# A decoder layer's rotary embedding: halves swapped by DMA behind the sine product, weights loaded into their low part's home

## The edit

In steps 0 and 1 the rotary embedding stays as it was. From step 2 on VectorE makes both products from the PSUM bank, with the cosine into `q_rot` or `k_rot` and with the signed sine into the new `turned`; two DMA transfers of 64 partitions each then move its halves, exchanged, into `swap` (two of 64 KB for a key, two of 128 KB for a query), and GpSimd subtracts `swap` from the cosine product (the sign of the table is for the exchanged place, so the sum becomes a difference). ScalarE's two copies, GpSimd's product and VectorE's addition of these 14 steps are gone. GpSimd's operations keep the places that its sine products had in its order. The two-slot stage for weights is gone: every weight lands where its low part will be written, and the low part overwrites it. The transfers are in a new order: `wq1` before `x` of the later batches, `wo1` to `wo3` and the context between the swaps, the first expert chunk in three parts between the swaps of step 12, the second chunk with the middle ones after the last rotation.

```diff
--- before.py
+++ after.py
@@ -30,7 +30,7 @@
 CB = CI // P
 PART = CC * CI
 CHUNK_W = 2 * PART + CB * C
-STAGES = 2
+BY_SCALAR = 2
 EARLY_CHUNKS = 2
 MIDDLE_CHUNKS = 3
 END_CHUNKS = CHUNKS - EARLY_CHUNKS - MIDDLE_CHUNKS
...
@@ -167,9 +167,9 @@
         ctx = ExitStack()
-        stage = sb(ctx, "stage", [P, STAGES, 1024], F32)
         ctx_raw = sb(ctx, "ctx_raw", [P, B, CC * C], F32)
         ctx_tmp = sb(ctx, "ctx_tmp", [P, CC * C], F32)
+        turned = sb(ctx, "turned", [P, 3, 2 * T], F32)
         ctx.close()
         ctx = ExitStack()
         raw_early = sb(ctx, "raw_early", [P, EARLY_CHUNKS, CHUNK_W], F32)
@@ -179,6 +179,10 @@
         ctx = ExitStack()
         proj_hi = sb(ctx, "proj_hi", [P, len(PROJ), 1024], F32R)
+
+        plain = ExitStack()
+        proj_raw = sb(plain, "proj_raw", [P, len(PROJ), 1024], F32)
+        plain.close()
         proj_lo = sb(ctx, "proj_lo", [P, len(PROJ), 1024], F32R)
         ctx.close()
         high_early = sb(top, "high_early", [P, EARLY_CHUNKS, CHUNK_W], F32R)
@@ -191,6 +195,9 @@
         ctx = ExitStack()
         out_hi = sb(ctx, "out_hi", [P, len(OUTS), 1024], F32R)
+        plain = ExitStack()
+        out_raw = sb(plain, "out_raw", [P, len(OUTS), 1024], F32)
+        plain.close()
         out_lo = sb(ctx, "out_lo", [P, len(OUTS), 1024], F32R)
         cos_sb = sb(ctx, "cos_sb", [P, T], F32)
         sin_sb = sb(ctx, "sin_sb", [P, T], F32)
...
@@ -411,21 +423,33 @@
             @block.sync
             def _(sp):
                 def load_piece(name):
-                    n = piece_no[name]
-                    if split_no[name] >= STAGES:
-
-                        sp.wait_ge(weight_lo, split_no[name] - STAGES + 1)
                     src = {"q": wq_in, "k": wk_in, "v": wv_in, "o": wo_in}[name[1]]
                     src = src.rearrange("p g n -> g p n")[int(name[2]) if len(name) > 2 else 0]
-                    sp.dma_start(stage[:, split_no[name] % STAGES, :], src).then_inc(piece_loaded[n], 16)
+                    sp.dma_start(w_raw(name), src).then_inc(piece_loaded[piece_no[name]], 16)
                 def load_x(b):
                     sp.dma_start(x_res[:, TPB * b:TPB * (b + 1), :],
                                  x_in[:, TPB * b:TPB * (b + 1), :]).then_inc(x_loaded[b], 16)
+                def load_part(c, part):
+                    cols = part_cols[part]
+                    sp.dma_start(raw_chunk(c)[:, cols],
+                                 expert_in[:, c * CHUNK_W + cols.start:c * CHUNK_W + cols.stop]
+                                 ).then_inc(chunk_loaded[c], 16)
+
                 def load_chunk(c):
-                    sp.dma_start(raw_chunk(c), expert_in[:, c * CHUNK_W:(c + 1) * CHUNK_W]
-                                 ).then_inc(chunk_loaded[c], 16)
+                    for part in (GATE, UP, DOWN):
+                        load_part(c, part)
+
+                def swap_halves(unit):
+
+                    kind, which, t = unit
+                    j, n = (0, T) if kind == "K" else (1 + t, 2 * T)
+                    sp.wait_ge(proj_free, unit_no[unit] + 1)
+
+                    sp.wait_ge(rope_done, 3 * (which - 1) + j + 1)
+                    sp.dma_start(swap[0:P // 2, j, 0:n], turned[P // 2:P, j, 0:n]).then_inc(swapped[j], 16)
+                    sp.dma_start(swap[P // 2:P, j, 0:n], turned[0:P // 2, j, 0:n]).then_inc(swapped[j], 16)
                 load_x(0)
                 load_piece("wk")
@@ -433,24 +457,30 @@
                 load_piece("wq0")
                 for dst, src in ((cos_sb, cos_in), (sin_sb, sin_in), (mask_sb, mask_in)):
                     sp.dma_start(dst[:], src).then_inc(tables_loaded, 16)
-                for b in range(1, B):
-                    load_x(b)
-                for name in split_order[2:4]:
-                    load_piece(name)
-                sp.dma_start(ctx_raw[:], ctx_in).then_inc(ctx_loaded, 16)
+                load_piece("wq1")
+                load_x(1)
+                load_piece("wv")
+                load_piece("wq2")
+                load_piece("wo0")
+                load_piece("wq3")
+                load_x(2)
+                load_x(3)
                 for dst, src in ((ident16, ident16_in), (router_raw, router_in), (sel_sb, sel_in), (expert_no, expert_no_in),
                                  (bias_sb, bias_in.to_broadcast([P, C]))):
                     sp.dma_start(dst[:], src).then_inc(late_loaded, 16)
-                for name in split_order[4:]:
-                    load_piece(name)
-
-                sp.wait_ge(weight_lo, len(PIECES))
-                sp.wait_ge(ctx_rounded, 1)
-                for c in range(EARLY_CHUNKS):
-                    load_chunk(c)
-
-                sp.wait_ge(proj_full, len(unit_no))
-                for c in range(EARLY_CHUNKS, EARLY_CHUNKS + MIDDLE_CHUNKS):
+                for s in range(BY_SCALAR, STEPS):
+                    for part, unit in enumerate((("K", s, 0), ("Q", s, 0), ("Q", s, 1))):
+                        swap_halves(unit)
+                        if s == 12:
+                            sp.wait_ge(ctx_rounded, 1)
+                            load_part(0, part)
+                    if s < 5:
+                        load_piece(f"wo{s - 1}")
+                    if s == 5:
+                        sp.dma_start(ctx_raw[:], ctx_in).then_inc(ctx_loaded, 16)
+
+                sp.wait_ge(rope_done, 3 * STEPS)
+                for c in range(1, EARLY_CHUNKS + MIDDLE_CHUNKS):
                     load_chunk(c)
                 sp.wait_ge(out_proj, STEPS)
@@ -747,8 +777,7 @@
                 def split_piece(name):
                     act.wait_ge(piece_loaded[piece_no[name]], 16)
-                    nc.scalar.activation(w_flat(name, 0), stage[:, split_no[name] % STAGES, :],
-                                         ACT.Copy).then_inc(weight_hi, 1)
+                    nc.scalar.activation(w_flat(name, 0), w_raw(name), ACT.Copy).then_inc(weight_hi, 1)
                 def proj(unit):
                     kind, which, t = unit
...
@@ -894,12 +923,10 @@
                         split_piece("wo2")
                     if turn >= 1:
                         query_high(turn + 1, 0)
-                    key(turn + 2)
                     if turn >= 1:
                         exps(turn, 2)
                     if turn == 0:
                         exps(0, 2)
-                    query(turn + 2, 0)
                     if turn >= 1:
                         exps(turn, 3)
                     if turn == 0:
@@ -910,7 +937,6 @@
                     if turn == 0:
                         split_piece("wq3")
                     pt_half(turn - 1, 1)
-                    query(turn + 2, 1)
                     if turn >= 1:
                         query_high(turn + 1, 1)
                     pt_half(turn - 1, 2)
@@ -966,12 +992,40 @@
                 def lower_piece(name):
                     dve.wait_ge(weight_hi, split_no[name] + 1)
-                    lower(w_flat(name, 1), stage[:, split_no[name] % STAGES, :], w_flat(name, 0)).then_inc(weight_lo, 1)
+                    lower(w_flat(name, 1), w_raw(name), w_flat(name, 0)).then_inc(weight_lo, 1)
+
+                def cosine(unit):
+                    kind, which, t = unit
+                    bank = proj_ps[:, unit_no[unit] % 2, :]
+                    if kind == "K":
+                        return nc.vector.tensor_tensor(k_rot[:, which % 2, :], bank[:, 0:T], cos_sb[:], ALU.mult)
+                    return nc.vector.tensor_tensor(
+                        q_rot[:, :, which % 2, 2 * t:2 * t + 2, :].rearrange("p b a n -> p a b n"),
+                        bank.rearrange("p (a b n) -> p a b n", a=2, b=TPB),
+                        cos_sb[:].rearrange("p (b n) -> p b n", b=TPB).unsqueeze(1).to_broadcast([P, 2, TPB, W]),
+                        ALU.mult)
                 def proj(unit):
                     kind, which, t = unit
                     u = unit_no[unit]
                     bank = proj_ps[:, u % 2, :]
+                    if kind in "KQ" and which >= BY_SCALAR:
+
+                        j = 0 if kind == "K" else 1 + t
+                        dve.wait_ge(proj_full, u + 1)
+
+                        dve.wait_ge(score_full, 4 * (which - 1))
+
+                        wait(dve, swapped[j], 32 * (which - BY_SCALAR))
+                        cosine(unit)
+                        if kind == "K":
+                            last = nc.vector.tensor_tensor(turned[:, 0, 0:T], bank[:, 0:T], sin_sb[:], ALU.mult)
+                        else:
+                            last = nc.vector.tensor_tensor(turned[:, j, :].rearrange("p (a n) -> p a n", a=2),
+                                                           bank.rearrange("p (a n) -> p a n", a=2),
+                                                           sin_sb[:].unsqueeze(1).to_broadcast([P, 2, T]), ALU.mult)
+                        last.then_inc(proj_free, 1)
+                        return
```

(78 more changed lines are left out.)

## The computation

```python
x = x + attention(layernorm(x))     # B=4, T=256, C=256, 16 query heads, 4 key heads, D=128, window W=128
x = x + quantised_cross(layernorm(x), ctx, bias)
x = x + experts(x)                  # 32 experts of 96, the best 4 of each token

def rotate_half(u):
    u1, u2 = split(u, 2, axis=-1)
    return concatenate([-u2, u1], axis=-1)

def attention(x):
    q, k, v = x @ wq, x @ wk, x @ wv
    q = q * cos + rotate_half(q) * sin
    k = k * cos + rotate_half(k) * sin
    probs = softmax(where(mask, q @ k.T / sqrt(D), -1e30))   # each block of 128 sees itself and the one before
    return (probs @ v) @ wo
```

## Where the time went without the edit

| | before |
|---|---|
| time, median of 3 (lowest to highest) | 293.28 us (293.19 to 295.74) |
| time of the profiled execution | 294.56 us |
| span of the profiled execution, slowest core | 292.8 us |
| busy TensorE, weight load, VectorE, ScalarE, GpSimd | 264.6, 239.3, 246.0, 213.1, 191.6 us |
| chain of work that ended last | TensorE 47%, VectorE 25%, GpSimd 8%, issue 7%, ScalarE 6%, DMA 4% |

### Its profile

One profiled execution on the slowest core, in us unless ns is written; L12 is line 12 of the kernel. 1 busy time (PEld: TensorE's weight loads), 2 busy tenths in 40 slices (PEclk: granted clock), 3 DMA queues, 4 the chain that ended last, 5 costly groups with the idle time before them and its releaser, 6 DMA issues.

```text
span 292.8 us, 5660 instructions; the slowest of 8 cores (288.5 to 292.8 us)
## 1 busy us (share of the span) xinstructions
PE 264.6 (90%) x1831; PEld 239.3 (82%) x1831; DVE 246.0 (84%) x652; ACT 213.1 (73%) x552; POOL 191.6 (65%) x156
## 2 busy tenths in 40 slices
PE   5868677999999989999989999999999978798986
PEld 2567666888998979999978899999999867587975
DVE  2569969999989999899999998998988645569993
ACT  1477586999998789697667978797969744856421
POOL 0147577856799785588796583867654595149980
PEclk9998889999999999999999999999999999999999
DMA  6994402000020000000044000000192001920000
GB/s 168 268 253 129 137 8 72 2 0 3 1 75 0 2 0 1 2 1 2 0 122 204 0 3 0 3 0 2 24 351 113 2 0 28 346 112 0 0 2 20
DMA packets 4781, 17.99 MB, mean 61 GB/s; under 512 B 912, under 2 KB 1808, under 8 KB 3600
## 3 DMA queue, kind: packets, MB, share of 16 engines
q1 hardware_dynamic: 4752, 17.63, 18.8%
HBM read 17.50 MB, written 0.13 MB: 60 GB/s over the span
## 4 chain that ended last, share of the span: by engine, by line
PE 47%; DVE 25%; POOL 8%; issue 7%; ACT 6%; DMA 4%; POOLq 1%; DVEq 0%; ACTq 0%
PE proj_ps L469 13%; PE acc_ps L469 10%; PE o_ps L469 8%; PE score_ps L469 5%; PE pt_ps L535 4%; POOL low_end L405 4%; POOL low_middle L405 4%; DVE q_rot L1007 3%; DMA raw_end<-expert_in 3%; DVE q_rot L990 3%; PE score_ps L522 3%; DVE pt_lo L964 2%; DVE xn L1102 2%; DVE o_lo L964 2%; DVE probs L1026 2%
## 5 line engine op out<-in xcount | busy, mean ns | idle before, releaser
L798 ACT ACTIVATE probs<-probs,row_max 128x128 f32<-128x128 f32 (+1 forms) x128 | 57.2, 450 | 11.9 <-DVE row_max L1026 11.1
L1436 POOL TENSOR_TENSOR probs<-probs,row_inv 128x512 f32<-128x512 f32 (+1 forms) x32 | 48.1, 1504 | 13.2 <-DVE row_inv L1049 13.2
L1409 POOL TENSOR_TENSOR swap<-swap,sin_sb 128x512 f32<-128x512 f32 x32 | 46.5, 1454 | 13.9 <-ACT swap L771 13.7
L469 PE MATMUL proj_ps<-xnt_hi,proj_hi 128*128 128x256 f32 x160 | 49.4, 309 | 4.9 <-DVE q_rot L990 2.3
L469 PE MATMUL proj_ps<-xnt_hi,proj_lo 128*128 128x256 f32 x160 | 46.9, 293 | 0.0
L469 PE MATMUL proj_ps<-xnt_lo,proj_hi 128*128 128x256 f32 x160 | 46.9, 293 | 0.0
L1007 DVE TENSOR_TENSOR q_rot<-q_rot,swap 128x512 f32<-128x512 f32 x32 | 38.9, 1215 | 0.0
L469 PEld LDWEIGHTS proj_ps<-xnt_hi,proj_hi 128*128 128x128 f32 x160 | 32.5, 203 | 7.1 <-DVE q_rot L990 2.7
L469 PE MATMUL acc_ps<-out_hi,o_hi 128*128 128x256 f32 x124 | 35.0, 282 | 0.0
L469 PE MATMUL acc_ps<-out_lo,o_hi 128*128 128x256 f32 x124 | 34.6, 279 | 0.0
L469 PE MATMUL acc_ps<-out_hi,o_lo 128*128 128x256 f32 x124 | 34.6, 279 | 0.0
(11 more groups left out here) (211 smaller groups left out, 827.9 us busy)
## 6 DMA issues: line engine op xcount, KB each, us to landing
raw_middle<-expert_in SPq DMA_DIRECT2D x3, 1152.0 KB, 10.6
raw_end<-expert_in SPq DMA_DIRECT2D x3, 1152.0 KB, 10.3
raw_early<-expert_in SPq DMA_DIRECT2D x2, 1152.0 KB, 9.1
stage<-wq_in SPq DMA_DIRECT2D x4, 512.0 KB, 4.6
stage<-wo_in SPq DMA_DIRECT2D x4, 512.0 KB, 4.4
x_res<-x_in SPq DMA_DIRECT2D x4, 256.0 KB, 6.6
ctx_raw<-ctx_in SPq DMA_DIRECT2D x1, 1024.0 KB, 8.9
stage<-wk_in SPq DMA_DIRECT2D x1, 512.0 KB, 6.2
```

Of the source, the lines that this page charges most:

```text
L469: last = nc.tensor.matmul(dst, a, b_, start=start and n == 0, stop=stop and n == 2, skip_group_check=skip)
L798: last = nc.scalar.activation(p, p, ACT.Exp, bias=row_max[:, s % 2, h, blk:blk + 1], scale=-1.0, accum_out=row_sum[:, s % 2, h, blk:blk + 1])
L1409: nc.gpsimd.tensor_tensor(v, v, sin_sb[:].unsqueeze(1).to_broadcast([P, 2, T]), ALU.mult).then_inc(rope_sin, 1)
L1436: nc.gpsimd.tensor_tensor(p, p, inv, ALU.mult).then_inc(prob_norm, 1)
```

## Measured

Run time went up by 7.7%.

The change made the kernel slower: 320.32 us in the median of four runs (315.87 to 323.25) against 293.91 us before, a ratio of 1.0765 (95% interval 1.0715 to 1.0815), about 22 us. The profiled execution took 317.71 us, its span is 315.9 us.

The account below looks back on a forecast made before the run. The prediction took TensorE to set the pace from 44 to 220 us, with VectorE busiest in the opening; 293.3 us less 2 later, less 2 in the opening, plus 1 for the key's transfer gave 290.3 us, range 284 to 297 us.

Parts of the forecast that it names:

- TensorE sets the pace between 44 and 220 us: From 44 to 220 us TensorE is busy 96% of the time, about 6 us idle, with VectorE just behind.
- VectorE's lighter work gives back 4 us: Product replaces addition on VectorE: about 2 us of TensorE's idle time returned, and 22 to 44 us shortened by about 2 us.
- the new loads count for nothing: Free weight homes change only the opening's loads; no transfer shown that arithmetic there waits for, so nothing was counted.
- the key's transfer just fits into the slack: In steady steps, the low part made after the key's subtraction ends at 196.7 to 197.1 us; scores start at 196.91.
- The way from VectorE's product to GpSimd's subtraction: The key's transfer, with its two halves and issue, estimated at 2.0 to 2.4 us, from products ending near 193.25 us.
- the sum: 293.3 us before, minus 2, minus 2, plus 1 for the key's longer way: about 290.3 us.
- The prediction's own slow case: Swap takes 3 us from product to subtraction, 13 steps each stall about 0.8 us: 299.7 us; slower by over 1%, 0.23.
- the 4 us of gain: The gain from VectorE's lighter work, still counted in the slow case that ends at 299.7 us.

## Looking back

### Why the prediction was wrong

The prediction was 290.3 us, with 284 to 297 us, and faster as the likeliest; the change took 315.87 and 317.71 us against 293.2 to 295.7 us before, a ratio of 1.0765.

The main cause: GpSimd, which takes its operations in order, now waits for two DMA transfers ahead of each subtraction of the rotary embedding, and operations that TensorE needs soon stand behind it. With the transfers running as they were but GpSimd not waiting for them (it subtracts the halves without their exchange) the kernel took 292.67 and 292.94 us; with no transfers 291.91 to 293.73 us, a ratio of 0.9944 (0.9911 to 0.9977). So the wait, with what follows from it, is the whole loss. The bytes, the issuing and the moved arithmetic are none of it.

Step by step:

- That TensorE sets the pace between 44 and 220 us: right, and it is why so little was to be won. It was busy for 169.7 of 176 us before. Without the wait it was busy for 170.7 us, and with the transfers left out the kernel gained 0.6%.
- That VectorE's lighter work gives back 4 us, 2 in the opening and 2 later: oversized. VectorE did lose 17 us of work (246.0 to 229.1 us), but what that and the rest of the change give back, with the transfers left out, is 0.6%, under 2 us. The opening gave nothing: from 22 to 44 us VectorE was busy for 21.0 us where it had been 19.5 us, and the first scores of step 1 came 0.65 us later.
- That the new loads count for nothing: right. Alone they made a ratio of 1.001 (0.9991 to 1.0028).
- That the key's transfer just fits into the slack and costs 0.0 to 0.2 us on each of 13 steps, about 1 us in all: this is the step that failed. The mechanism was right (GpSimd in order, the low part that the next scores need behind the key's subtraction), the size was not. TensorE waited ahead of the first scores in each of the 13 steps, for 0.30 to 2.72 us and 16.6 us in all. Two sizes under it were off. The way from VectorE's product to GpSimd's subtraction, put at 2.0 to 2.4 us, was 2.67 to 2.75 us for eleven of the fourteen keys and up to 3.75 us for the others. One transfer of 64 KB alone lands in 2.0 us, but the key needs two, they are issued one behind the other, and the second issue starts 0.53 us after VectorE's end. And the product ended 3.17 us, in the mean of the 13 steps, ahead of the moment at which TensorE was ready for the scores, where the prediction had 3.66 us (193.25 to 196.91 us). The Trainium skill, page "DMA: Bandwidth & Descriptors", section "Anatomy of one DMA — SWDGE (gpsimd) path", has a fixed part of about 2.0 us and the bytes at 436 GB/s for one transfer issued by GpSimd; an estimate by it is 2.15 us for 64 KB and 2.3 us for 128 KB. The trace's 2.0 and 2.3 us, issued by SyncE, agree within 0.15 us.
- What the sum had no term for is the transfer of the first query pair, whose subtraction stands ahead of the normalisation of the probabilities in GpSimd's order; from product to subtraction the 28 query transfers took 2.99 us at best. With the low part that the next scores need moved ahead of the key's subtraction, which cures only what the prediction had looked at, the kernel took 313.1 to 314.69 us, 3 of 22 us less, and TensorE's wait moved to the transposes of the probabilities. With the first query pair's subtraction moved behind half of the normalisation as well, it took 303.44 and 305.63 us; with it one place later still, 300.2 to 301.29 us. So about 16 of the 22 us came back by three moves in GpSimd's order, 13 of them by the two moves of the query's subtraction. The key's and the query's waits partly hide each other: taking away one alone shows the other.
- TensorE's clock had no term either. Its granted clock was 0.77 in the 7.5 us behind each of two waits, of 2.69 and 2.72 us, and 1.00 from 56 to 240 us otherwise, and the longer stretch holds 4.6 us more of busy time. With GpSimd not waiting the clock was 1.00 from 44 to 220 us, so this too follows from the wait.
- The prediction's own slow case, 3 us from product to subtraction and 0.8 us lost on each step, ended at 299.7 us. The way was near that; the loss on each step was 1.3 us in the mean, the 4 us of gain set against it were under 2 us, and the query's transfer and the clock were not in it.
- The loss is also no single stall: the first scores of step 1 were 0.65 us late, those of step 7 11.4 us, those of step 15 22.8 us. A stall of TensorE delays the next projection, whose transfer starts later by as much, so a step that is late stays late and adds its own. Before the change there was little idle time to catch up in: TensorE was busy for 96% of a steady stretch.

What remains of the kernel in the best order tried, about 6 us, was lost in a few turns with other work on GpSimd and VectorE. One such place is seen in the trace, a wait of 2.90 us where it had been 1.05 us, behind a copy of VectorE that took 2.31 us instead of 0.80 us; no run took it away, and the other places stay open. That the wait with its order is the cause is shown; how much of each single microsecond belongs to the key or the query is known only in the order in which the moves were made.

### What to carry to other kernels

Replacing an engine's copy by a transfer trades busy time for latency: price it from the last write to the first use, with every issue in a row, and hold that against the slack of the step, not against the engine's share. Then go down the order of the engine that waits, and ask of each operation behind the wait who needs it and when; an operation that needs no transfer belongs ahead of one that does. The Trainium skill, page "DMA: Bandwidth & Descriptors", section "Rules for kernel authors", advises to issue a DMA early, compute, and wait on its semaphore late. The runs agree: here the change of GpSimd's order alone brought the ratio from 1.0765 to 1.0203.

Work taken from engines that are not the limit brought almost nothing: 45 us less on ScalarE and 17 us less on VectorE were worth 0.6% once nothing waited.

### What the runs showed of the hardware

A transfer within SBUF of 64 KB landed in 2.0 us and one of 128 KB in 2.3 us, in the median: half the bytes saved 0.3 us. Issuing one cost SyncE 0.46 us, the second of a pair 0.60 us. Three of the 42 second issues took 1.46 to 1.65 us; two of these were keys', and made the two longest ways from product to subtraction, 3.73 and 3.75 us. What held these issues up the trace does not say. And 9 MB of such transfers beside the arithmetic (26.81 MB on the queue instead of 17.63) slowed nothing measurable: 292.67 and 292.94 us with them, 291.91 to 293.73 us without.

GpSimd's subtraction of 128 x 512 took 1.30 us in the median, its product of the same size in the kernel before 1.33 us. Single products took up to 1.78 us, so that the means are 1.32 and 1.45 us.

One copy of VectorE, 128 x 128, is the same in all eight kernels (before, changed, and six variants of it). It took 0.23 us in the three in which GpSimd's making of a weight's low part (`out_lo`, 2.4 us) came later, and 0.80 to 2.31 us in the five in which it ran beside it; in these five it ended 0.08 us after GpSimd's operation.
